# Graph attention and a mixture of experts on one core: the last attention unit in halves, and shared steps, ranks and tail in a new order

## The edit

- The last unit's `normalise`, `elu`, `add_elu` and `norm_stats(3)` become `last_normalise`, `last_elu` and `last_sums`, which work on one half of 128 tokens after the other with semaphores of their own; the merge of the statistics stays one.
- `norm_rstd(3)` makes the power alone. `hat(3)` moves from ScalarE to VectorE as `last_hat`: two tensor_scalar that subtract the mean and multiply, placed between `top_two_in(2)` and `top_two(2)`.
- Six shared steps run ahead of the tiles (`BEGUN` = 6) and two behind them. On TensorE `up(3)` goes ahead of `ranks(3)`, `warm` of 2, 8 and 8 becomes 5 and 6, `down(2)` and `up(4)` go ahead of `turn_table`, `up(5)` and `down(3)` behind it; `down(4)` to `down(7)` run behind the tiles. On VectorE step 2 goes ahead of `tables()`, step 3 behind it, step 4 behind `base(0)`, step 5 behind the first copied weights. The first two `tile_up` wait for steps 4 and 5.
- In the tail both `gate_tanh` stand ahead of ScalarE's loads, and the half `base(3)` ahead of the sums of graphs 1 and 2.

```diff
--- before.py
+++ after.py
@@ -48,7 +48,8 @@
     TILES = (TOKENS * TOP // HALF + EXPERTS) // 2
     SHARED_STEPS = SHARED * B
 
-    EARLY = SHARED_STEPS // 2
+
+    EARLY, BEGUN = SHARED_STEPS // 2, SHARED_STEPS - SHARED
 
 
 
@@ -246,6 +247,8 @@
 
         pv_out, pv_turned = [sem(f"pv_out{i}") for i in range(2)], sem("pv_turned")
         elu_exp = sem("elu_exp")
+
+        half_z, half_exp, half_elu, half_sum = sem("half_z"), sem("half_exp"), sem("half_elu"), sem("half_sum")
         z_done, elu_act, elu_sum, z_turned, h1_ready = (sem("z_done"), sem("elu_act"), sem("elu_sum"),
                                                         sem("z_turned"), sem("h1_ready"))
         x2_ready, n_var_ready, n_rstd_ready = sem("x2_ready"), sem("n_var_ready"), sem("n_rstd_ready")
@@ -434,6 +437,9 @@
 
             def norm_rstd(a):
                 pool.wait_ge(n_var_ready, a + 1)
+                if a == B - 1:
+                    pool.tensor_tensor(n_rstd[:, a], n_var[:, a], minus_half[:], ALU.pow).then_inc(n_rstd_ready, 1)
+                    return
                 link(pool.tensor_tensor(n_rstd[:, a], n_var[:, a], minus_half[:], ALU.pow))
                 for t in range(T):
                     last = pool.tensor_scalar(n_shift[:, a, t:t + 1], meanvar[:, t, 0:1], n_rstd[:, a, t:t + 1],
@@ -580,6 +586,15 @@
                 act.wait_ge(elu_exp, k + 1)
                 act.activation(z[:], z[:], ACT.Relu).then_inc(elu_act, 1)
 
+            def last_elu():
+
+                act.wait_ge(x2_ready, B - 1)
+                for t in range(T):
+                    act.wait_ge(half_z, t + 1)
+                    act.activation(att[:, t], z[:, t], ACT.Exp).then_inc(half_exp, 1)
+                    act.wait_ge(half_exp, t + 1)
+                    act.activation(z[:, t], z[:, t], ACT.Relu).then_inc(half_elu, 1)
+
             def evict_h1(a):
                 act.wait_ge(z_turned, a + 1)
                 if a >= 2:
@@ -617,8 +632,6 @@
                 act.wait_ge(n_rstd_ready, a + 1)
                 if a == 2:
                     act.wait_ge(scattered[0], 16 * TOP * T)
-                if a == B - 1:
-                    act.wait_ge(pv_done, PAIRS * NU)
                 for t in range(T):
                     last = act.activation(rows_of[a][:, 0, t, 0:D], x_res[:, a, t], ACT.Identity,
                                           bias=n_shift[:, a, t:t + 1], scale=n_rstd[:, a, t:t + 1])
@@ -726,17 +739,16 @@
             evict_pv(k, 1)
             gate_tanh(0)
             hat(2)
-            elu(k)
+            last_elu()
             evict_hat(2)
             copy_hat(2)
             gate_tanh(1)
             route_exp(2)
-            hat(3)
             evict_hat(3)
             copy_hat(3)
             route_exp(3)
-            gate_tanh(2)
-            gate_tanh(3)
+            for s in range(2, BEGUN):
+                gate_tanh(s)
             tile_xt(0)
             for j in range(TILES + 2):
                 if j + 1 < TILES:
@@ -747,14 +759,12 @@
                     tile_tanh(j)
                 if 0 <= j - 2 < TILES:
                     tile_y(j - 2)
-            for s in range(EARLY, SHARED_STEPS - 2):
+            for s in range(BEGUN, SHARED_STEPS):
                 gate_tanh(s)
             for i in range(Y_SLOTS):
                 act.wait_ge(y_sent[i], 16 * len(range(i, TILES, Y_SLOTS)))
             for g in range(B):
                 act.dma_start(y_got[g][:, 1], y_view[g][:, T * D:2 * T * D]).then_inc(y_landed[g][1], 16)
-            for s in range(SHARED_STEPS - 2, SHARED_STEPS):
-                gate_tanh(s)
 
         @block.vector
         def _(dve):
@@ -888,6 +898,46 @@
                     dve.wait_ge(xg_ready, a + 1)
                     dve.scalar_tensor_tensor(x_res[:, a], att[:], gate[:, 0:1], x_res[:, a],
                                              ALU.mult, ALU.add).then_inc(x2_ready, 1)
+
+            def last_normalise():
+
+                dve.wait_ge(pv_turned, NU)
+                pv = ps_nat[:].rearrange("p t (h o) -> p t h o", h=HEADS)
+                link(dve.reciprocal(inv_sum[:].unsqueeze(3), pv[:, :, :, F_OUT:HO]))
+                dve.wait_ge(elu_sum, NU - 1)
+                for t in range(T):
+                    last = dve.tensor_tensor(z[:, t].rearrange("p (h o) -> p h o", h=HEADS), pv[:, t, :, 0:F_OUT],
+                                             inv_sum[:, t].unsqueeze(2).to_broadcast([P, HEADS, F_OUT]), ALU.mult)
+                    last.then_inc(half_z, 1)
+
+            def last_sums():
+
+                a = B - 1
+                dve.wait_ge(xg_ready, a + 1)
+                dve.wait_ge(n_rstd_ready, a)
+                for t in range(T):
+                    dve.wait_ge(half_elu, t + 1)
+                    link(dve.scalar_tensor_tensor(att[:, t], att[:, t], 1.0, z[:, t], ALU.min, ALU.add))
+                    dve.scalar_tensor_tensor(x_res[:, a, t], att[:, t], gate[:, 0:1], x_res[:, a, t],
+                                             ALU.mult, ALU.add).then_inc(half_sum, 1)
+                    dve.wait_ge(half_sum, t + 1)
+                    mark(dve.bn_stats(stats[:, t, :], x_res[:, a, t, :]))
+                settle()
+                for t in range(T):
+                    mark(dve.bn_aggr(meanvar[:, t, :], stats[:, t, :]))
+                settle()
+                dve.scalar_tensor_tensor(n_var[:, a], meanvar[:, :, 1], EPS, meanvar[:, :, 1], ALU.add, ALU.max
+                                         ).then_inc(n_var_ready, 1)
+
+            def last_hat():
+
+                a = B - 1
+                dve.wait_ge(n_rstd_ready, a + 1)
+                dve.wait_ge(pv_done, PAIRS * NU)
+                for t in range(T):
+                    last = dve.tensor_scalar(rows_of[a][:, 0, t, 0:D], x_res[:, a, t], meanvar[:, t, 0:1],
+                                             n_rstd[:, a, t:t + 1], ALU.subtract, ALU.mult)
+                last.then_inc(xhat_ready, 1)
 
             def norm_stats(a):
                 dve.wait_ge(x2_ready, a + 1)
@@ -1109,11 +1159,11 @@
             norm_stats(2)
             weigh(1)
             positions(1)
-            normalise(k)
+            last_normalise()
             shared_step(0)
-            add_elu(k)
-            norm_stats(3)
+            last_sums()
             top_two_in(2)
+            last_hat()
             top_two(2)
             hot(2)
             weigh(2)
@@ -1124,11 +1174,12 @@
             hot(3)
             weigh(3)
             positions(3)
+            shared_step(2)
             tables()
-            shared_step(2)
+            shared_step(3)
             whole_tables()
             base(0)
-            shared_step(3)
+            shared_step(4)
             dve.wait_ge(up_landed, 64)
             dve.wait_ge(down_landed, 32)
             dve.wait_ge(table_i_ready, 1)
@@ -1144,6 +1195,7 @@
             load_experts(0)
             for j in range(W_AHEAD):
                 pick_weights(j, of_tile[j])
+            shared_step(5)
             base(1)
             for j in range(TILES):
                 if j % 8 == 4 and j + 4 < TILES:
@@ -1153,16 +1205,15 @@
                 tile_hid(j)
                 result_rows(j)
             settle()
-            for s in range(EARLY, SHARED_STEPS - 1):
+            for s in range(BEGUN, SHARED_STEPS):
                 shared_step(s)
             base(2)
             for k in range(TOP):
                 bring(0, k)
-            shared_step(SHARED_STEPS - 1)
+            base(B - 1, range(T - 1))
             for g in (1, 2):
                 for k in range(TOP):
                     bring(g, k)
-            base(B - 1, range(T - 1))
             for k in range(TOP):
                 bring(B - 1, k, range(T - 1))
             last_half()
@@ -1268,8 +1319,9 @@
             def turn_pv(k):
                 for half in range(2):
                     pe.wait_ge(pv_out[half], k + 1)
-                take(0, z_done, k + 1)
-                take(1, z_done, k + 1)
+                reader = (z_done, k + 1) if k < NU - 1 else (half_z, T)
+                take(0, *reader)
+                take(1, *reader)
                 for t in range(T):
                     for j in range(PAIRS):
                         last = pe.transpose(ps_nat[:, t, j * P:(j + 1) * P], pv_t[:, j, t * P:(t + 1) * P], ident[:])
@@ -1338,7 +1390,7 @@
 
             def up(s, ks=range(2)):
                 g, e = s // SHARED, EXPERTS + s % SHARED
-                if EARLY <= s < EARLY + 2:
+                if BEGUN <= s < BEGUN + 2:
                     pe.wait_ge(h_done, TILES)
                 if s >= 2:
                     pe.wait_ge(ug_read, s - 1)
@@ -1383,6 +1435,8 @@
                 pe.wait_ge(xt_out, j + 1)
                 if j >= 2:
                     pe.wait_ge(h_done, j - 1)
+                else:
+                    pe.wait_ge(ug_read, BEGUN - 1 + j)
                 for c in range(C):
                     for i in range(2):
```

(20 more changed lines are left out.)

## The program it belongs to

```python
x = x + tanh(g_xattn) * gat2(gat1(ctx, adj=layernorm(x)))   # 4 graphs of 256 nodes, 8 heads of 32
x = x + tanh(g_ffn)   * ffn(layernorm(x))                   # 1024 tokens of 256

def gat_layer(x, adj, W, a_self, a_neigh, b):               # alpha = softmax over neighbours
    feat = einsum('nf,hfo->hno', x, W)
    e = leaky_relu(attn_self[:, :, None] + attn_neigh[:, None, :], 0.2)
    alpha = softmax(e + -1e10 * (1 - adj))
    return elu(concat_heads(alpha @ feat + b))

def ffn(x):                                                 # 16 experts of width 128, top 2, and a shared one of 256
    logits = x @ router_w.T
    idx = top_k(logits + router_bias, 2); w = softmax(logits)[idx] / sum
    out = sum over the 2 experts: w_e * (silu(x @ Wu[e]) * (x @ Wg[e])) @ Wd[e]
    return out + (silu(x @ Su) * (x @ Sg)) @ Sd
```

## Baseline

| | us |
|---|---|
| median of 3 runs | 206.76 |
| lowest and highest run | 202.15 and 207.87 |
| profiled execution | 201.63 |
| its span, first to last instruction | 199.5 |

### One profiled run, no edit

The page is one execution under the profiler, slowest core; times in us unless marked ns, Lnnn a source line. Parts: engine busy times, 40 slices in busy tenths (PEclk is TensorE's granted clock), DMA queues, the critical chain, the costliest instruction groups (busy, mean ns, idle before and its releaser), DMA issues.

```text
span 199.5 us, 4043 instructions
## 1 busy us (share of the span) xinstructions
PE 172.8 (87%) x1137; PEld 115.1 (58%) x1137; DVE 153.5 (77%) x491; ACT 96.1 (48%) x252; POOL 79.8 (40%) x116
## 2 busy tenths in 40 slices
PE   0286999999999999998997985499999999998962
PEld 0065456566767675665765774395555555545841
DVE  6986999989989899989997875728676676740494
ACT  2063647594888383866118320005566565653100
POOL 8067563512141414342275574300545455455000
PEclk9999999999999999999999999679999999999997
DMA  3799999999999940000031021223444444411684
GB/s 128 216 395 430 424 420 424 416 414 424 288 357 350 412 194 0 3 0 2 0 109 55 14 102 71 83 80 81 132 150 129 147 126 146 127 61 79 184 316 158
DMA packets 18358, 38.13 MB, mean 191 GB/s; under 512 B 2785, under 2 KB 13602, under 8 KB 16162
## 3 DMA queue, kind: packets, MB, share of 16 engines
q1 hardware_dynamic: 15488, 31.25, 43.7%
q0 software_dynamic: 1920, 5.26, 7.0%
q10 hardware_dynamic: 930, 1.38, 1.9%
HBM read 14.53 MB, written 23.35 MB: 190 GB/s over the span
## 4 chain that ended last, share of the span: by engine, by line
PE 70%; DVE 17%; issue 5%; ACT 3%; POOL 2%; another core or an unknown queue 1%; POOLq 0%; DVEq 0%; ACTq 0%
PE ps_pv L1264 15%; PE ps_edge L1389 12%; PE ps_edge L1248 6%; PE ps_pv L1410 5%; PE ps_nat L1378 4%; PE ps_edge L1347 4%; PE ps_feat L1228 4%; PE ps_nat L1275 4%; DVE prob L867 3%; PE ps_rows L1211 2%; PE ps_nat L1190 2%; PE ps_nat L1185 2%; PE ps_pv L1358 2%; DVE x_res L1050 2%; PE ps_nat L1237 1%
## 5 line engine op out<-in xcount | busy, mean ns | idle before, releaser
L867 DVE SCALAR_TENSOR_TENSOR prob<-ps_edge,t_nat,mask_t 128x256 f32<-128x256 f32 x128 | 54.0, 477 | 3.3 <-PE ps_edge L1248 2.3
L487 POOL DMA_INDIRECT y_tok<-pv_t,y_row x24 | 23.1, 963 | 33.8 <-DVE y_row L1018 21.5
L1264 PE MATMUL ps_pv<-prob,feat 128*33 128x256 f32 x256 | 35.2, 397 | 0.6 <-issue 0.5
L1389 PE MATMUL ps_edge<-up_w,xt 128*64 x96 | 25.9, 392 | 0.0
L1389 PE MATMUL ps_edge<-up_now,xt 128*64 128x256 f32 x96 | 25.9, 392 | 0.0
L1264 PEld LDWEIGHTS ps_pv<-prob,feat 128*33 128x33 f32 x256 | 12.5, 113 | 12.3 <-issue 4.1
L1248 PE MATMUL ps_edge<-rows_r,sel_row 128*128 128x256 f32 x64 | 16.7, 348 | 1.8 <-DVE prob L867 1.5
L416 POOL TENSOR_TENSOR rows_r<-rows_q,rows_h 128x256 fp32r<-128x256 f32 x8 | 5.9, 731 | 30.9 <-ACT rows_h L549 30.9
L479 POOL DMA_INDIRECT x_rows<-x_hat,pos x12 | 12.2, 1019 | 10.2 <-DVE pos L955 7.1
L1248 PEld LDWEIGHTS ps_edge<-rows_r,sel_row 128*128 128x128 f32 x64 | 10.3, 205 | 9.8 <-issue 5.3
L1347 PE MATMUL ps_edge<-x_t,up_w 128*128 128x256 f32 x64 | 15.5, 385 | 0.0
(11 more groups left out here) (188 smaller groups left out, 381.6 us busy)
## 6 DMA issues: line engine op xcount, KB each, us to landing
x_rows<-x_t SPq DMA_DIRECT2D x16, 1024.0 KB, 16.4
mask_t<-x_rows SPq DMA_DIRECT2D x48, 64.5 KB
up_w<-in_wu SPq DMA_DIRECT2D x1, 2048.0 KB, 30.3
up_w<-in_wg SPq DMA_DIRECT2D x1, 2048.0 KB, 11.2
down_w<-in_wd SPq DMA_DIRECT2D x1, 2048.0 KB, 10.1
x_res<-in_x SPq DMA_DIRECT2D x3, 256.0 KB, 3.7
out<-x_res SPq DMA_DIRECT2D x3, 256.0 KB, 2.1
prob<-y_tok SPq DMA_DIRECT2D x2, 256.0 KB, 3.4
```

Source lines behind the costliest of these rows:

```text
L487: pool.indirect_dma_start(y_tok[:], bass.IndirectOffsetOnAxis(y_row[:, j % R_SLOTS:j % R_SLOTS + 1], 0), y_sb[:, j % Y_SLOTS, :], None).th ...
L867: last = dve.scalar_tensor_tensor(prob[:, n % 4, c, :], ps_edge[n // 2 % 2][:, h % 2, :], t_nat[:, k % 2, c, 0, h:h + 1], mask_t[:, a, c, ...
L1264: last = pe.matmul(ps_pv[at:at + HO, j, :], feat[:, k % 2, c, h, :], prob[:, (HEADS * k + h) % 4, c, :], start=(c == 0), stop=(c == C - 1))
L1389: last = pe.matmul(ps_edge[j % 2][rows_at, 0, :].rearrange("p (k f) -> p k f", k=2), xt[:, j % 2, c, rows_at], up_w[:, bass.ds(experts[j], ...
```

## On the chip

The edit saved 1.4% of the run time.

The changed kernel takes 200.21 us (median of 4 runs, 199.56 to 205.53) against 204.87 for before beside it; the ratio is 0.986, 95% interval 0.982 to 0.991. Forecast were 0.985 and a median of 203.7. The ratios compare the faster runs alone: in the second series they leave out seven of the changed kernel's 12 runs (202.6 to 207.6) and seven of the 19 of before (206.8 to 209.2), and with all of them the two medians, 203.04 and 203.13, are alike.

The account below looks back on a forecast made before the run. TensorE sets the tile stage, a serial chain the hand-over, VectorE's queue the tail. Front -1.5 and tail -1.5 give -3.0 us on a 199.5 span: 198.6 profiled, ratio 0.985, median 203.7, range 199.2 to 207.6.

Parts of the forecast that it names:

- the front's term: Hand-over up to the first tile_up: tile_up(0) at about 132.9 us, limited by tile loads; -1.5 us.
- the tail's: Stretch behind the tiles: last sum ends at 194.35 against 197.37; -1.5 us beyond the front, -2.2 if the clock stays up.
- Part 1, halves: Last attention unit in halves: n_var 0.1 us earlier, between 0 and -0.3; nearly nothing.
- Part 2 and what is late next: hat(3) on VectorE ready at 112.6, 1.15 us earlier; ranks(2) then delays turn_hat(3) to 114.3-114.45, eating the whole gain.
- the page's rule: At hat(3): two-port VectorE instructions and GpSimd block each other, hat up to 1 us late; by the row 0.1 at most.
- Part 3: Shared steps around ranks(3): placed moves from 121.52 to 120.15 unless the late release returns; table ready 0.75 us earlier.
- the late release: In before, ranks(3) released 2.6 us late by something the profile doesn't name; zero to 2.6 may remain.
- The rival with this name: Late release of ranks(3) returns: placed at 122.7, front +0.75, -0.75 in all, 200.9 us, scaled 206.0; chance 0.20.
- Clock: Around the table: down(2) and up(4) fill TensorE, clock stays at its upper level; table_i at 126.2 against 127.23, -1.0 us.
- Part 4: Tail: two up and four down remain; the read-back, not VectorE, is late; -1.5 us beyond the front.
- Sum: Whole kernel: -1.5 - 1.5 = -3.0 us on a span of 199.5; ratio 0.985.
- The rival that ends slower: Clock falls at the table after late ranks(3): tile_up(0) at 136.7, +2.2; +0.7 with the tail, scaled 207.5; chance 0.12.

Follow-up runs that it names:

- e4: Changed kernel with the last unit and hat(3) as before (whole sums, hat on ScalarE), parts 3 and 4 kept; ratio to before 0.987.
- e6: Changed kernel with turn_hat(3) ahead of ranks(2) on TensorE; 208.29 us in one run whose clock rose at 35.7 us, total not comparable.
- e9: Changed kernel again with no edit, the second series of timed runs; ratio to before 0.986, profiled execution 199.96 us.
- e8: Changed kernel with VectorE's and ScalarE's tail order as before, six shared steps still ahead of the tiles; 202.05 us, ratio to before 0.993.
- e13: Changed kernel with four shared steps ahead of the tiles, TensorE's and ScalarE's tail as before, VectorE's new tail order kept; 203.97 us, ratio to before 1.011.
- e7: Changed kernel with turn_hat(3) ahead of ranks(2), step 1 behind hot(3), down(1) and up(3) behind ranks(3); 201.25 us, ratio 0.991.
- e11: e7 with more idle products (6 and 4 for 0 and 1) in the gap ahead of ranks(3); 202.69 us profiled, 200.19 the lowest of 4.
- e10: e4 with 14 idle products in place of 5 behind ranks(3); ratio 0.990.
- e2: Changed kernel with ranks(3) ahead of up(3) on TensorE again; 202.03 us, ratio to before 0.998, profile of 199.76 us.
- e12: Changed kernel with GpSimd waiting for ranks(3) before graph 2's scatters, timed; 206.50 us, ratio to before 1.027.
- e3: Changed kernel without the idle products warm(5) behind ranks(3); 204.57 us in one run, mean clock 0.957.

## Afterwards

### Why the prediction came out right

The ratio was right (0.986 for 0.985), but in part by luck. The two profiles, 201.63 and 199.56 us, give 0.990: the front's term did not come, and the tail's came out larger than forecast. The profiled execution of before was quicker than its timed runs that the ratio goes by (202.15 and 202.98), which adds what the profiles lack. The median of 203.7 was not met (200.21): it was scaled from 206.76, and two of the three runs behind that figure took 5 us and more above the profile.

**Part 1, halves: right.** From the first z to n_var it took 4.55 us, before 4.64: 0.1 earlier, as forecast.

**Part 2 and what is late next: right.** The two instructions of the hat took 0.73 us (forecast 0.65), ready at 112.85 (112.6 to 112.9). The scatter beside it took 1.17 us, against 1.06 for the same one in before; the hat lost 0.1 at most, so the row and not the page's rule held (the Trainium skill, Advanced Engine Details and Errata, Mode Summary). both_hot(2) came 1.2 us later (forecast 0.95) and turn_hat(3) at 114.61, forecast 114.3 to 114.45. e4 confirms the price: 0.6 us for the two parts together. That ranks(2) is what eats the gain was only a third of it (e6): with turn_hat(3) ahead of ranks(2) VectorE is the late one.

**Part 3: the step that failed.** "If it doesn't return, placed moves from 121.52 to 120.15." ranks(3) ended at 120.42, near the forecast, but the late release returned, in the profile of the result at ranks(3) itself (122.13), in e9 at the table. The rival with this name gave +0.75 for the front, from a hold of 2.6 us; the hold was 1.7 and the front 0, in e9 -0.5. The term was -1.5. In the sum's own terms: the first load was forecast at 127.9, from the last scatter, and went out at 129.92, 2.0 late, as `placed` was; from there to tile_up(0) 5.0 were forecast and 4.56 measured. What I had not seen is the second half of it: with ranks(3) released in time the same delay can fall on the table, where it costs nearly as much. Taking the late release as an accident of one place was the error; each profiled execution with a whole clock from 118 to 125 had it somewhere. Why TensorE's signals are held stays open.

**Clock: right.** Half rate at 126 to 132 is gone in both profiles of the changed kernel, with TensorE busy 5.42 and 4.42 of 6 us there. That a dip can begin at other places in other runs isn't covered by the forecast.

**Part 4: right in mechanism, too small.** The read is the late one, as forecast, and the adds wait for it (4.26 us); VectorE itself waits for reads 0.4 us only. The term was -1.5 beyond the front; it is -2.1, for two reasons of about equal size. The last read landed at 193.66, where the forecast's way of counting gives 194.0 without the front's 1.5 (its 192.4 should have been 192.5). And from there to the end of the last sum it took 1.65 us, not 1.95, since the clock held until 194.2 and the four adds took 1.40 us, not the 2 that half rate costs. In e9, where the clock fell at 194.0, the adds took 1.68 us and began 12.13 us after the first tail up, not 11.50, and the tail gave -1.2. So its size is -1.2 to -2.1, by two executions. The profiles of e8 and e13 show that neither half of part 4 does it alone.

**Sum.** -3.0 forecast on the span, -2.0 and -1.6 measured. In the timed runs the ratio is 0.986 in both series.

**The rival that ends slower** (the clock falls at the table) didn't occur in a profile of the changed kernel; in e7 its mechanism did, one handshake earlier: a gap of 1.68 us, half clock, and work queued ahead of turn_table at half rate.

### What to carry to other kernels

A release that comes late for no reason in the profile isn't gained by moving the work behind it: look whether the next handshake of the same engine takes the delay over, and profile the same kernel twice. Work put ahead of a long stage pays in the tail only if the order of the queues there lets the late resource (here the read-back) be the last one; do both or neither. Idle products went with a whole clock where they filled a gap that was really there (e11) and changed nothing elsewhere (e10).

### What the runs showed of the hardware

- TensorE's releases came up to 4.4 us late (down(2) in e9 ended at 123.29 and signalled at 127.65). VectorE's signals that are recorded in that time, for instructions ended between 123.35 and 125.53, went out within 0.02 us of their ends. All of TensorE's signals of that time, those of down(2), up(4) and turn_table, came together (127.65 to 127.80), just as the last scatter's landings were recorded (127.61 to 127.98). Elsewhere the same: the release at 122.10 and landings at 122.41 to 122.90 in the changed kernel, 121.50 and 121.61 to 122.06 in before, 127.54 and 127.32 to 127.56 in e2.
- With no scatter beside, the release came after 0.04 us (e12, e3). With scatters beside it can too: turn_table in e12, ranks(3) in e2. Beside the 24 indirect DMAs of the tile stage, which start 1.48 us apart or more (the scatters 1.27), no recorded signal of TensorE came over 0.03 us late: 38 from 134 to 182 us in the changed kernel. What connects TensorE's signals with GpSimd's writes no row names.
- The granted clock can fall where TensorE is hardly idle: in e10 at 116.9, after 3.40 us of work in 4.
